# First norm of a pre-norm transformer layer: another order of loads, combined rails and bank emptying, and a share for GpSimd

## The chip, the cores and the metric

One Trainium2 chip, eight cores, each with its own copy of the same program and two of the sixteen sequences; nothing passes between cores. The metric is device microseconds of the slowest core. A core has TensorE (PE, matrix products into PSUM), VectorE (DVE), ScalarE (ACT), GpSimd (POOL), SyncE (SP, which here only issues DMAs), and 16 DMA engines that all queues share. PSUM has eight banks of 128 x 512 float32.

## The reference

```python
x = L0_attn_x_BSE                       # [16, 2048, 1024] float32
x = x + _L0_attn_ref(_layernorm(x), w_q, w_k, w_v, w_o)      # causal, 16 heads of 64
x = x + _L0_ffn_ref(_layernorm(x), rail_maker, rail_up_proj, w_cproj)

def _layernorm(x, axis=-1, eps=1e-5):
    m = jnp.mean(x, axis=axis, keepdims=True)
    v = jnp.var(x, axis=axis, keepdims=True)
    return (x - m) / jnp.sqrt(v + eps)

# _L0_ffn_ref: 64 rails of 16 channels, 4 heads
y = jnp.einsum('btri,hrij->bthrj', xr, rail_maker)
z = jnp.einsum('bthrj,hrkj->bthrk', y, rail_up_proj)
out = gelu(z.reshape(b, t, -1)) @ w_cproj.T
```

The two small products of a rail have nothing between them, so the kernel multiplies `rail_maker` and `rail_up_proj` with each other once, on the chip ("combined rails"), and keeps the result in `rails`.

## The kernel before

Tokens lie along the free dimension, channels on the partitions: `x[:, c, t]` is chunk c (128 channels) of eight. A sequence of 2048 tokens is worked in four spans of 512. For each of its two sequences s the program makes the first norm, then attention over eight pairs of heads p (`step_of`, 40 steps each), then the second norm and the products with `w_cproj` (L546). The order on each engine is written out by hand, one function per engine (`tensor`, `scalar`, `vector`, `gpsimd`, `sync`); engines meet only at semaphores, and each engine takes its instructions strictly in their written order. `Plan` holds the order of the units of the projections; its first nine are K, V, V for each of the spans 0, 1 and 2.

The part around the change is the first norm of sequence 0, spans 20 to 23 in the code (20 + sp). Round sp of it has:

- `sync` (L1020, L1022) issues five constants, then the four spans of x. `gpsimd` (L955 to L967) issues the two inputs of the rails, `makbuf` and `upbuf`, then `wqs`, `wks` and `wvs` of the first two heads. Neither queue waits for anything.
- `vector`: `cast` (L711) makes bfloat16 copies of the eight chunks of the next span, in one instruction; `apply` (L730 `scr<-x,scr`, L738 `ln<-scr`) subtracts the mean and multiplies with rstd, chunk by chunk, with two scratch halves in turn; `variance` (L719); `evacuate` (L758, L760, L763) empties the PSUM banks of the units K, V, V of the span before.
- `scalar`: `square` of the next span (L580), `rstd` (L602 Ln, L604 Exp), `mean` (L595, L596). The first multiplication of a span waits for `rstd`.
- `tensor`: sums over channels with a matrix of ones, "M" (L380) for the mean and "S" (L383) for the squares; then K (L347, eight matmuls of 512 columns, head pair 0) and two V units (L356, 16 matmuls of 256 columns each). K of a span waits for chunk 7 of `ln`. These units use banks 6 and 7 in turn, and each waits until the unit two before is emptied.

Before all that, `tensor` combines the rails: 32 groups of four small matmuls (L435), group G into bank 4 + G % 4, which waits until ScalarE has copied group G - 4 out (L639, `rails<-PS`).

After round three comes the fourth K, one V, SK (the sums of squared keys per head), four Q units, the last V, SQ, BP (a bound for the softmax), all emptied by `vector`, and then the first score matmul (L477). Attention has its own interleaving, which the change does not touch.

```python
for G in range(32):                                    # tensor, L431
    if G >= 4:
        pe.wait_ge(g.rail.sem, g.rail.at(G - 4))
...
for sp in range(4):                                    # vector, L844
    cast(0, 20 + sp, 0, 8)
    if sp:
        for c in range(9):
            apply(0, 19 + sp, c)
        variance(0, 20 + sp, 2 * (sp % 2) + 1)
        for unit in plans[0].pre[3 * sp - 3:3 * sp]:
            evacuate(0, unit, 6 + plans[0].number[unit] % 2)
```

## Time and profile before

| | us |
|---|---|
| median of three runs | 3044.37 (3044.01 to 3048.63) |
| the profiled execution | 3045.05 |
| its span, slowest core (core 2) | 3043.4 |
| spans of all cores | 3033.7 to 3043.4 |
| TensorE busy | 2740.8 (90%) |
| VectorE busy | 1686.0 (55%) |
| ScalarE busy | 1292.2 (42%) |
| GpSimd busy | 208.0 (7%) |
| fourth K to first score | 113.84 to 131.87 |

Busy time of an engine is an average over the whole program and tells little of one stage. The first norm is the first 114 us. In a timeline a row has the start, the time from start to end of a run of like instructions, their engine, line, operation, what they write and read, and in brackets how long the engine was idle ahead of them and what ended that. Matmul durations overlap, so differences of starts tell more than their sums.

### The profile page before, as it was taken

What the parts mean: (1) busy time and instruction counts of PE and PEld (TensorE: products, weight loads), DVE (VectorE), ACT (ScalarE), POOL (GpSimd) and SP (SyncE); (2) the same over time, 40 slices, a digit from 0 to 9 for tenths busy, and PEclk for the clock granted to TensorE, in tenths of its full rate; (3) what the DMA queues carried; (4) which work ended last, traced back from release to release, by engine and by line L of the source; (5) the groups of instructions that cost most, each with busy time, mean ns of one, the idle gap of its engine ahead of it and who ended that gap; (6) DMA issues with size and microseconds to landing.
All of it is one profiled execution on the core that took longest, in us unless ns stands there. A gap on an engine that the chain in (4) does not pass through costs nothing.

```text
span 3043.4 us, 45351 instructions; the slowest of 8 cores (3033.7 to 3043.4 us)
## 1 busy us (share of the span) xinstructions
PE 2740.8 (90%) x14492; PEld 1123.3 (37%) x14752; DVE 1686.0 (55%) x2777; ACT 1292.2 (42%) x1236; POOL 208.0 (7%) x306
## 2 busy tenths in 40 slices
PE   4688888887799999999998999989789999999999
PEld 2332233232344444444443333323234444444444
DVE  4655566447766675756444445444665555454544
ACT  3266666765332323232303777776532232323230
POOL 0010100000111111110020000000000000000001
PEclk8899899989999999999998999999899999999999
DMA  7343543502699999995463110050134444444446
GB/s 158 63 101 67 132 98 84 147 7 77 193 262 274 262 266 270 276 270 185 163 214 42 14 16 8 8 139 1 56 107 141 141 139 152 139 139 140 151 152 208
DMA packets 133968, 415.48 MB, mean 137 GB/s; under 512 B 42096, under 2 KB 58736, under 8 KB 104944
## 3 DMA queue, kind: packets, MB, share of 16 engines
q1 hardware_dynamic: 54928, 277.02, 27.6%
q0 software_dynamic: 78816, 135.55, 20.0%
q8 instruction: 132, 2.16, 0.3%
q14 instruction: 92, 0.75, 0.1%
HBM read 376.09 MB, written 88.08 MB: 153 GB/s over the span
## 4 chain that ended last, share of the span: by engine, by line
PE 79%; issue 7%; DVE 7%; ACT 5%; DMA 2%; DVEq 0%; ACTq 0%; SPq 0%; POOL 0%; POOLq 0%
PE PS L546 51%; PE PS L347 5%; PE PS L501 5%; PE PS L477 5%; PE PS L356 4%; ACT EX L660 3%; PE PS L373 3%; PE PS L424 3%; DVE ln L738 2%; PE PS L515 1%; DMA x<-xt 1%; PE PS L507 1%; PE PS L383 1%; PE PS L380 1%; DVE EX L868 1%
## 5 line engine op out<-in xcount | busy, mean ns | idle before, releaser
L546 PE MATMUL PS<-slot,W 128*128 128x512 bf16 x7004 | 1586.4, 381 | 42.7 <-DVE slot L837 25.7
L546 PEld LDWEIGHTS PS<-slot,W 128*128 128x128 bf16 x7168 | 682.8, 98 | 883.1 <-issue 102.3
L910 DVE TENSOR_TENSOR x<-x,PS 128x512 f32<-128x512 f32 x896 | 611.2, 685 | 687.9 <-PE PS L546 687.4
L634 ACT ACTIVATE slot<-PS 128x2048 bf16<-128x2048 f32 x256 | 480.6, 1877 | 1086.6 <-PE PS L424 1086.5
L660 ACT ACTIVATE EX<-PS,bias 128x1024 bf16<-128x1024 f32 (+3 forms) x640 | 623.1, 983 | 324.7 <-PE PS L477 316.5
L837 DVE TENSOR_TENSOR slot<-slot,slot 128x2048 bf16<-128x2048 bf16 x256 | 311.0, 1218 | 0.4
L501 PE MATMUL PS<-EX,vst 128*64 128x512 bf16 (+3 forms) x1280 | 226.2, 371 | 94.0 <-DVE EX L868 56.1
L477 PE MATMUL PS<-qT,kT 64*128 64x512 bf16 (+3 forms) x1280 | 235.5, 364 | 17.2 <-DVE vst L763 7.6
L875 DVE TENSOR_TENSOR DS<-EX,EX 128x1024 bf16<-128x1024 bf16 x192 | 132.4, 690 | 155.2 <-ACT EX L660 131.3
L347 PE MATMUL PS<-ln,wks 128*128 128x512 bf16 x473 | 150.3, 415 | 47.7 <-DVE ln L738 29.9
L501 PEld LDWEIGHTS PS<-EX,vst 128*64 128x64 bf16 x1280 | 76.4, 108 | 282.0 <-issue 278.4
L356 PE MATMUL PS<-wvs,ln 128*128 128x256 bf16 x1024 | 146.3, 277 | 8.3 <-DVE vst L763 6.9
L373 PE MATMUL PS<-avt,wos 128*128 128x512 bf16 x496 | 130.2, 404 | 23.2 <-DVE x L786 16.1
L347 PE MATMUL PS<-ln,wqs 128*128 128x512 bf16 x482 | 143.5, 396 | 4.0 <-DVE vst L763 1.4
L477 PEld LDWEIGHTS PS<-qT,kT 64*128 64x128 bf16 x1280 | 62.4, 93 | 207.2 <-issue 202.3
L868 DVE TENSOR_TENSOR EX<-EX,masks 128x256 bf16<-128x256 bf16 x256 | 73.8, 289 | 113.6 <-ACT EX L660 112.5
L424 PE MATMUL PS<-ln,rails 32*128 32x512 bf16 x1024 | 101.3, 386 | 17.5 <-ACT slot L634 17.5
L1011 POOL DMA_DIRECT2D y<-x x64 | 34.7, 542 | 1163.6 <-DVE x L910 1161.2
L356 PEld LDWEIGHTS PS<-wvs,ln 128*128 128x128 bf16 x1024 | 89.2, 99 | 57.8 <-issue 42.1
L758 DVE CAST kT<-PS 128x512 bf16<-128x512 f32 x64 | 44.0, 688 | 72.4 <-PE PS L347 71.4
L507 PE MATMUL PS<-EX,ones 128*64 128x512 bf16 (+3 forms) x512 | 83.3, 313 | 0.0
L786 DVE TENSOR_TENSOR x<-x,PS 128x512 f32<-128x512 f32 x64 | 43.3, 685 | 66.4 <-PE PS L373 66.2
(87 smaller groups left out, 1370.2 us busy)
## 6 DMA issues: line engine op xcount, KB each, us to landing
W<-wS SPq DMA_DIRECT2D x224, 1024.0 KB, 6.1
x<-xt SPq DMA_DIRECT2D x12, 2048.0 KB, 26.5
pwf<-wcp POOLq DMA_DIRECT2D x48, 512.0 KB, 9.1
wS<-pwf POOLq DMA_DIRECT2D x48, 512.0 KB, 11.6
wS<-pzf POOLq DMA_DIRECT2D x48, 512.0 KB, 8.2
y<-x POOLq DMA_DIRECT2D x64, 256.0 KB, 4.4
xs<-xt SPq DMA_DIRECT2D x4, 2048.0 KB, 11.0
pwa<-wcp POOLq DMA_DIRECT2D x16, 512.0 KB, 8.3
```

Of the source, the lines that this page charges most:

```text
L347: ins = pe.matmul(out, w[:, j * 128:(j + 1) * 128], ln[:, j, sp * 512:(sp + 1) * 512], start=(j == 0), stop=(j == 7))
L356: ins = pe.matmul(out[:, (j // 8) * 256:(j // 8) * 256 + 256], ln[:, c, t * 128:(t + 1) * 128], wvs[k % 2][:, c * 256:(c + 1) * 256], star ...
L373: ins = pe.matmul(out, wos[ec // 4][:, j * 512 + (ec % 4) * 128:j * 512 + (ec % 4) * 128 + 128], avt[:, j, sp * 512:(sp + 1) * 512], start ...
L424: ins = pe.matmul(bank(4 + t), rails[32 * t:32 * t + 32, G * 128:G * 128 + 128], ln[32 * t:32 * t + 32, grp, sp * 512:(sp + 1) * 512], sta ...
L477: ins = pe.matmul(bank(2 * (n % 2) + h)[:, 0:w], kT[p % 2][64 * h:64 * h + 64, kt * 128:kt * 128 + 128], qT[p % 2][64 * h:64 * h + 64, c0: ...
L501: ins = pe.matmul(bank(4)[64 * h:64 * h + 64, lo:lo + w], vst[(p // 2) % 2][:, vcol + 64 * h:vcol + 64 * h + 64], EX[v % 6][:, 512 * h:512 ...
L546: ins = pe.matmul(bank(e), W[k % 3][:, e * 1024 + j * 128:e * 1024 + j * 128 + 128], op[:, j * 512:(j + 1) * 512], start=(j == 0 and ph in ...
L634: act.activation(slot[where[u][blk]][:, (r % 2) * 2048:(r % 2) * 2048 + 2048], PS[:, 2048:4096], AF.Gelu).then_inc(g.gelu.sem, g.gelu.tick ...
L660: act.activation(EX[n % 6].ap().rearrange("p (h c) -> p h c", h=2)[:, :, 0:w], PS[:, 1024 * (n % 2):1024 * (n % 2) + 1024].rearrange("p (h ...
L837: dve.tensor_tensor(out, a, b, op).then_inc(g.tsum.sem, g.tsum.tick(s, u, name, half))
L875: dve.tensor_tensor(DS[(kt // 2) % 2][:], EX[v % 6][:], EX[(v + 1) % 6][:], ALU.add).then_inc(g.dsum.sem, g.dsum.tick(s, v))
L910: dve.tensor_tensor(to, to, bank(e), ALU.add).then_inc(g.add.sem, g.add.tick(s, u, idx))
```

## The change

In the program for sequence 0, up to attention:

1. `sync` issues span 0 of x first, then the constants, then the other spans. `gpsimd` issues nothing until span 0 has landed (`xl[0]`), then `wqs`, `wks` and `wvs` of the first heads, then `makbuf` and `upbuf`, then the weights of the next heads. `makbuf` gets another place in SBUF.
2. The 32 groups of combined rails no longer stand at the start but behind the units of rounds one, two and three (10, 11 and 11 of them), in banks 4 and 5 in turn: a group waits for the copy of the group two before.
3. The nine units of rounds one to three are emptied by ScalarE (`first_unit`): for K a square and a copy straight from PSUM, for V a copy. VectorE's `evacuate` of them is gone. ScalarE's order in a round becomes square, rstd, mean, three units, copies of rails; in the third round rstd of span 3 is put between the units and the copies.
4. VectorE normalizes chunks 0 to 5 of a span in place of 0 to 7. GpSimd does chunks 6 and 7 (`apply_first`): two subtractions in place in x (they wait for the cast, the square and the mean), then two multiplications into `ln` (they wait for rstd). K waits for both engines. The signal `lng` carries it.

```diff
@@ tensor @@
-                    pe.wait_ge(g.ln.sem, g.ln.at(s, "1", sp, 7)) if s == 0 else pe.wait_ge(g.lnl.sem, 128)
+                    if s == 0:
+                        pe.wait_ge(g.ln.sem, g.ln.at(s, "1", sp, 5))
+                        pe.wait_ge(g.lng.sem, g.lng.at(sp))
+                    else:
+                        pe.wait_ge(g.lnl.sem, 128)
...
-        for G in range(32):
-            if G >= 4:
-                pe.wait_ge(g.rail.sem, g.rail.at(G - 4))
+        def combined(G):
+            if G == 0:
+                pe.wait_ge(g.mk.sem, 16)
+                pe.wait_ge(g.up.sem, 16)
+            if G >= 2:
+                pe.wait_ge(g.rail.sem, g.rail.at(G - 2))
             for t in range(4):
-                ins = pe.matmul(bank(4 + G % 4)[32 * t:32 * t + 32, 0:128],
+                ins = pe.matmul(bank(4 + G % 2)[32 * t:32 * t + 32, 0:128],
...
+                        for G in range((0, 0, 10, 21)[sp], (0, 10, 21, 32)[sp]):
+                            combined(G)
@@ scalar @@
+        def first_unit(unit):
+            out = bank(6 + plans[0].number[unit] % 2)
+            act.wait_ge(g.unit.sem, g.unit.at(0, unit))
+            if unit[0] == "K":
+                cut = slice(unit[2] * 512, (unit[2] + 1) * 512)
+                act.activation(sqk[:, cut], out, AF.Square)
+                act.activation(kT[0][:, cut], out, AF.Copy).then_inc(g.eva.sem, g.eva.tick(0, unit))
+            else:
+                act.activation(vst[0][:, unit[2] * 512:(unit[2] + 1) * 512], out, AF.Copy
+                               ).then_inc(g.eva.sem, g.eva.tick(0, unit))
...
                     mean(0, 20 + sp, 2 * (sp % 2))
-                rstd(0, 23)
+                    if sp:
+                        for unit in plans[0].pre[3 * sp - 3:3 * sp]:
+                            first_unit(unit)
+                        if sp == 3:
+                            rstd(0, 23)
+                        for G in range((0, 0, 10, 21)[sp], (0, 10, 21, 32)[sp]):
+                            act.wait_ge(g.comb.sem, g.comb.at(G))
+                            act.copy(rails[:, G * 128:(G + 1) * 128], bank(4 + G % 2)[:, 0:128]
+                                     ).then_inc(g.rail.sem, g.rail.tick(G))
@@ vector @@
-                        for c in range(9):
+                        for c in range(7):
                             apply(0, 19 + sp, c)
                         variance(0, 20 + sp, 2 * (sp % 2) + 1)
-                        for unit in plans[0].pre[3 * sp - 3:3 * sp]:
-                            evacuate(0, unit, 6 + plans[0].number[unit] % 2)
@@ gpsimd @@
+        def apply_first(sp):
+            cut = slice(sp * 512, (sp + 1) * 512)
+            scr = scr_s[sp % 2]
+            gp.wait_ge(g.cast.sem, g.cast.at(0, 20 + sp, 7))
+            gp.wait_ge(g.square.sem, g.square.at(0, 20 + sp, 7))
+            gp.wait_ge(g.eva.sem, g.eva.at(0, ("M", 20 + sp)))
+            for c in (6, 7):
+                gp.tensor_tensor(x[:, c, cut], x[:, c, cut], scr[:, 0:512], ALU.subtract
+                                 ).then_inc(g.lng.sem, g.lng.tick(sp, c))
+            gp.wait_ge(g.rstd.sem, g.rstd.at(0, 20 + sp))
+            gp.wait_ge(g.unit.sem, g.unit.at(0, ("S", 20 + sp)))
+            gp.wait_ge(g.lng.sem, g.lng.at(sp, 7))
+            for c in (6, 7):
+                gp.tensor_tensor(ln[:, c, cut], x[:, c, cut], scr[:, 512:1024], ALU.mult
+                                 ).then_inc(g.lng.sem, g.lng.tick(sp))
...
-        gp.dma_start(makbuf[:], mkT).then_inc(g.mk.sem, 16)
-        gp.dma_start(upbuf[:], upT).then_inc(g.up.sem, 16)
+        gp.wait_ge(xl[0].sem, 16)
...
+                if s == 0 and p == 0:
+                    gp.dma_start(makbuf[:], mkT).then_inc(g.mk.sem, 16)
+                    gp.dma_start(upbuf[:], upT).then_inc(g.up.sem, 16)
+            if s == 0:
+                for sp in range(4):
+                    apply_first(sp)
```

ScalarE before, from the square of span 1 to the square of span 3 (`slot_47` and `slot_48` hold the squares, `scr_53` and `scr_54` mean and rstd of even and odd spans):

```order
L580 ACTIVATE slot_48<-x 128x4096
L602 ACTIVATE scr_53<-scr_53,eps 128x512
L604 ACTIVATE scr_53<-scr_53 128x512
L595 ACTIVATE scr_54<-PS 128x512
L596 ACTIVATE scr_54<-PS 128x512
L580 ACTIVATE slot_47<-x 128x4096
L602 ACTIVATE scr_54<-scr_54,eps 128x512
L604 ACTIVATE scr_54<-scr_54 128x512
```

ScalarE after, from the mean of span 1 to the mean of span 2:

```order
L610 ACTIVATE scr_54<-PS 128x512
L611 ACTIVATE scr_54<-PS 128x512
L658 ACTIVATE sqk<-PS 128x512
L659 ACTIVATE kT_68<-PS 128x512
L661 ACTIVATE vst_64<-PS 128x512 x2
L679 CAST rails<-PS 128x128 x10
L594 ACTIVATE slot_47<-x 128x4096
L617 ACTIVATE scr_54<-scr_54,eps 128x512
L619 ACTIVATE scr_54<-scr_54 128x512
L610 ACTIVATE scr_53<-PS 128x512
```

Between the mean of span 1 and its rstd (L602, now L617) there stood one square; now four reads of banks of span 0's units and ten copies of rails stand ahead of that square.

GpSimd before, from the program's start to its first wait:

```order
L955 DMA makbuf<-mkT 128x1024
L956 DMA upbuf<-upT 128x4096
L961 DMA wqs_81<-wq 128x8x128
L963 DMA wks_83<-wk 128x8x128
L967 DMA wvs_85<-wv 128x8x256
L961 DMA wqs_82<-wq 128x8x128
```

GpSimd after, from its wait for span 0 to the norm of span 0:

```order
L1006 DMA wqs_81<-wq 128x8x128 [waits s_xl0]
L1008 DMA wks_83<-wk 128x8x128
L1012 DMA wvs_85<-wv 128x8x256
L1015 DMA makbuf<-mkT 128x1024
L1016 DMA upbuf<-upT 128x4096
L1006 DMA wqs_82<-wq 128x8x128
L1008 DMA wks_84<-wk 128x8x128
L1012 DMA wvs_86<-wv 128x8x256
L992 TENSOR_TENSOR x<-x,scr_53 128x512 [waits s_cast,s_square,s_eva]
L992 TENSOR_TENSOR x<-x,scr_53 128x512
L998 TENSOR_TENSOR ln<-x,scr_53 128x512 [waits s_rstd,s_unit,s_lng]
```

The rails have moved behind the first three weights, and the first of all these loads waits for span 0.

## Rows read from the trace of the kernel before

**Rows 1.** Span and mean granted TensorE clock of the slowest core.

```profile
core 2: 3043.4 us, clock 0.966
```

**Rows 2.** TensorE's timeline up to the first score: start, length, instruction, idle before.

```profile
16.19 0.61 PE L435 MATMUL PS<-upbuf,makbuf 32*32 32x128 bf16 x16 [16.19 <-DMA upbuf<-upT]
18.28 5.13 PE L435 MATMUL PS<-upbuf,makbuf 32*32 32x128 bf16 x100 [1.48 <-ACT rails L639]
...
51.45 3.57 PE L347 MATMUL PS<-ln,wks 128*128 128x512 bf16 x8 [6.75 <-DVE ln L738]
54.82 4.74 PE L356 MATMUL PS<-wvs,ln 128*128 128x256 bf16 x32
...
73.50 3.57 PE L347 MATMUL PS<-ln,wks 128*128 128x512 bf16 x8 [5.50 <-DVE ln L738]
76.87 3.97 PE L356 MATMUL PS<-wvs,ln 128*128 128x256 bf16 x32
...
98.07 3.66 PE L356 MATMUL PS<-wvs,ln 128*128 128x256 bf16 x32
113.84 3.19 PE L347 MATMUL PS<-ln,wks 128*128 128x512 bf16 x7 [12.11 <-DVE ln L738]
...
131.87 0.41 PE L477 MATMUL PS<-qT,kT 64*128 64x512 bf16 x2
```

**Rows 3.** Busy time by stage: stretch, PE, PEld, DVE, ACT, POOL, clock, DMA share, GB/s.

```profile
2.00:16.00 14.00, 0.00 (x0) 0.00 (x0) 0.00 (x0) 0.00 (x0) 6.08 (x8) 1.00 0.90 135
60.20:81.50 21.30, 12.42 (x55) 6.30 (x56) 15.49 (x23) 5.94 (x5) 0.00 (x0) 0.76 0.00 0
116.00:122.00 6.00, 5.28 (x30) 2.94 (x29) 2.40 (x4) 0.00 (x0) 0.00 (x0) 0.79 0.96 342
```

**Rows 4.** VectorE's timeline in the first norm.

```profile
25.81 2.29 DVE L711 CAST ln<-x 128x4096 bf16<-128x4096 f32 x1 [24.62 <-DMA x<-xt]
...
41.62 0.69 DVE L738 TENSOR_TENSOR ln<-scr 128x512 bf16<-128x512 f32 x1 [1.68 <-ACT scr L604]
...
60.27 2.28 DVE L711 CAST ln<-x 128x4096 bf16<-128x4096 f32 x1
62.47 1.29 DVE L730 TENSOR_TENSOR scr<-x,scr 128x512 f32<-128x512 f32 x2
...
81.55 2.28 DVE L711 CAST ln<-x 128x4096 bf16<-128x4096 f32 x1
```

**Rows 5.** ScalarE's timeline in the first norm.

```profile
16.57 1.28 ACT L639 ACT_TABLE_LOAD   x1 [16.57 <-PE PS L435]
17.87 5.10 ACT L639 CAST rails<-PS 128x128 bf16<-128x128 f32 x25
...
36.43 3.62 ACT L580 ACTIVATE slot<-x 128x4096 bf16<-128x4096 f32 x1 [3.43 <-DMA x<-xt]
39.96 0.70 ACT L602 ACTIVATE scr<-scr,eps 128x512 f32<-128x512 f32 x1
...
46.34 3.62 ACT L580 ACTIVATE slot<-x 128x4096 bf16<-128x4096 f32 x1 [2.70 <-DMA x<-xt]
```

**Rows 6.** Span 1 in the chain of waits; loads, us from issue to landing.

```profile
4.17 32.18 DMA x<-xt
...
wvs<-wv POOLq DMA_DIRECT2D x1, 512.0 KB, 40.6
...
wks<-wk POOLq DMA_DIRECT2D x1, 256.0 KB, 30.9
...
xs<-xt SPq DMA_DIRECT2D x1, 2048.0 KB, 9.2
```

**Rows 7.** GpSimd's timeline: a memset, and two DMA issues.

```profile
0.50 0.10 POOL L181 MEMSET const-float32-0.0<- 128x1 f32 x1 [0.50 <-issue]
...
4.53 0.92 POOL L967 DMA_DIRECT2D wvs<-wv  x1
...
128.21 0.88 POOL L973 DMA_DIRECT2D wqs<-wq  x1 [120.13 <-PE PS L347]
```

More of the change, by code:

```diff
@@ L44 @@
            "unit", "evd", "eva", "sqd", "selm", "bsq", "bias", "cast", "square", "mean", "var", "lgv", "rstd",
-           "nsub", "ln", "score", "expo", "mask", "dsum", "value", "dmm", "rlog", "rcp", "avt",
+           "nsub", "ln", "lng", "score", "expo", "mask", "dsum", "value", "dmm", "rlog", "rcp", "avt",
            "pld0", "pld1", "psum", "pa0", "pa1", "ps", "wl0", "wl1", "wl2", "prod", "zmm", "gelu", "tsum", "add",
@@ L217, in emit_program @@
     avt = sb("avt", [128, 16384], BF16, O_SLOT).ap().rearrange("p (c t) -> p c t", c=8)
-    makbuf = sb("makbuf", [128, 1024], BF16, O_SLOT + 32768)
+    makbuf = sb("makbuf", [128, 1024], BF16, O_SLOT + 57344)
     upbuf = sb("upbuf", [128, 4096], BF16, O_SLOT + 40960)
@@ L266, in emit_program @@
     plans = [Plan(0), Plan(1)]
+    FIRST = plans[0].pre[0:9]
     where = [{"B21": 5, "B11": 7, "B12": 0, "B22": 1, "T1": 2, "T2": 3, "T3": 0, "T4": 4, "spare": 6}]
@@ L331, in emptied @@
         def emptied(s, unit):
-            sem = g.eva if unit[0] == "M" else g.evd
+            sem = g.eva if unit[0] == "M" or (s == 0 and unit in FIRST) else g.evd
             pe.wait_ge(sem.sem, sem.at(s, unit))
@@ L361, in piece @@
                     pe.wait_ge(g.sqd.sem, g.sqd.at(s, kind[1], p, 3))
+                    if s == 0 and p == 0:
+                        pe.wait_ge(g.eva.sem, g.eva.at(0, FIRST[-1]))
                 ins = pe.matmul(out[32 * j:32 * j + 32, :], ind[:], sqk[:, j * 512:(j + 1) * 512],
@@ L394, in beside @@
                     pe.wait_ge(g.gelu.sem, g.gelu.at(0, 15, 7))
-                else:
-                    pe.wait_ge(g.rail.sem, g.rail.at(31))
             piece(s, unit, j, 6 + i % 2)
@@ L473, in tensor @@
                         pe.wait_ge(g.eva.sem, g.eva.at(0, ("M", 23)))
+                        pe.wait_ge(g.eva.sem, g.eva.at(0, FIRST[-1]))
                     if n % NSTEP == 0:
@@ L491, in tensor @@
                             pe.wait_ge(g.gelu.sem, g.gelu.at(0, 15, 7))
+                        else:
+                            pe.wait_ge(g.rail.sem, g.rail.at(31))
                         if b == 0 and p % 2 == 0:
@@ L589, in mean @@
             if sp >= 22:
-                act.wait_ge(g.ln.sem, g.ln.at(s, sp - 2, 7))
+                act.wait_ge(g.ln.sem, g.ln.at(s, sp - 2, 5))
+                act.wait_ge(g.lng.sem, g.lng.at(sp - 22))
             elif sp >= 20 or sp in (10, 0):
@@ L635, in gelu @@
                            ).then_inc(g.gelu.sem, g.gelu.tick(s, u, r))
-        for G in range(32):
-            act.wait_ge(g.comb.sem, g.comb.at(G))
-            act.copy(rails[:, G * 128:(G + 1) * 128], bank(4 + G % 4)[:, 0:128]).then_inc(g.rail.sem, g.rail.tick(G))
+        def first_unit(unit):
[5 more added lines that the diff above has]
+                act.activation(kT[0][:, cut], out, AF.Copy).then_inc(g.eva.sem, g.eva.tick(0, unit))
+            else:
+                act.activation(vst[0][:, unit[2] * 512:(unit[2] + 1) * 512], out, AF.Copy
+                               ).then_inc(g.eva.sem, g.eva.tick(0, unit))
         act.wait_ge(g.one.sem, 1)
@@ L726, in apply @@
             src, _, _, scr, out = buffers(s, sp)
-            if c < 8:
+            if c < (6 if sp >= 20 else 8):
                 if c >= 2:
@@ L839, in vector @@
         dve.memset(eps[:], 1e-5).then_inc(g.one.sem, 1)
-        dve.wait_ge(g.cst.sem, 80)
         for s in range(2):
@@ L846, in vector @@
                     if sp:
-                        for c in range(9):
+                        for c in range(7):
                             apply(0, 19 + sp, c)
                         variance(0, 20 + sp, 2 * (sp % 2) + 1)
-                        for unit in plans[0].pre[3 * sp - 3:3 * sp]:
-                            evacuate(0, unit, 6 + plans[0].number[unit] % 2)
                     else:
                         variance(0, 20, 1)
-                for c in range(9):
+                for c in range(7):
                     apply(0, 23, c)
@@ L968, in gpsimd @@
                              ).then_inc(wvl[p].sem, wvl[p].land(s, p))
+                if s == 0 and p == 0:
+                    gp.dma_start(makbuf[:], mkT).then_inc(g.mk.sem, 16)
[3 more added lines that the diff above has]
+                    apply_first(sp)
             for p in range(7):
@@ L985, in gpsimd @@
                     if p == 0:
-                        gp.wait_ge(g.ln.sem, g.ln.at(0, 23, 7))
+                        gp.wait_ge(g.ln.sem, g.ln.at(0, 23, 5))
                         load_piece(0)
@@ L1018, in sync @@
     def sync(sy):
-        for dst, src in ((masks, h_mask), (ones, h_ones), (ind, h_ind), (onesf, h_onesf), (sel, h_sel)):
-            sy.dma_start(dst[:], src.ap()).then_inc(g.cst.sem, 16)
         for sp in range(4):
@@ L1023, in sync @@
                          ).then_inc(xl[sp].sem, xl[sp].land("first"))
+            if sp == 0:
+                for dst, src in ((ones, h_ones), (masks, h_mask), (ind, h_ind), (onesf, h_onesf), (sel, h_sel)):
+                    sy.dma_start(dst[:], src.ap()).then_inc(g.cst.sem, 16)
         for s in range(2):
             if s == 0:
-                sy.wait_ge(g.ln.sem, g.ln.at(0, 23, 7))
+                sy.wait_ge(g.ln.sem, g.ln.at(0, 23, 5))
+                sy.wait_ge(g.lng.sem, g.lng.at(3))
                 for k in range(4):
```

2 lines of the change are left out of this document (removed).

## The prediction, made before the changed kernel ran

> **What bounds the kernel now.** I read the span and clock of the cores, then the busy time by stage, then the timelines of TensorE, VectorE, ScalarE and GpSimd and the landings of the loads, up to 132 us. The slowest core spans 3043.4 us at a granted clock of 0.966 [rows 1]. The change touches only what comes before attention, which begins when TensorE issues its first score matmul at 131.87 us [rows 2]; from there the order on every engine is the same. So the question is where that start moves. In the second round (a span of 512 tokens) TensorE is busy 12.4 of 21.3 us and VectorE 15.5 [rows 3]: neither is full, and they wait for each other in turn.
>
> The ring of that round: VectorE casts the next span (60.27, 2.28 us), then makes the 16 operations of this span's norm, from 62.47 on, of 0.69 us each [rows 4]. TensorE waited 5.50 us for the last of them, then does K (3.57) and two V units (3.97), from 73.50 to 80.84 [rows 2]; VectorE empties the last V and casts again at 81.55 [rows 4]. The period is 81.55 - 60.27 = 21.3 us. ScalarE is off this ring: its 3.62 us square of a span, and the two steps that make rstd, lie beside it [rows 5]. The last V units of rounds one, two and three end at 59.56, 80.84 and 101.73 us, the fourth K starts at 113.84, and 18.03 us later the scores start [rows 2].
>
> **The DMA part.** Span 0 is cast at 25.81, on landing; span 1 lands at 4.17 + 32.18 = 36.4, and ScalarE, free for 2.70 us, takes span 2 at 46.34 [rows 4 to 6]: ten us a span. Beside them went the rails (TensorE had waited for upbuf until 16.19 [rows 2]) and the weights: wks took 30.9 us and wvs 40.6 us from issue, wvs issued at 4.53 and landed at 45.1 [rows 6, 7]. One weight load goes along with one span. A load of span size alone (xs) took 9.2 us [rows 6] and moved at 342 GB/s [rows 3]. After the change span 0 is issued first, at about 1.1 us, and GpSimd waits for it: it lands at 10.3 us. GpSimd's weights start to move some 2.5 us later, when a third of span 1 is through. At ten us for a pair that gives spans 1, 2 and 3 at 20, 29 and 37 us, wqs at 22, wks at 32 and wvs at 39 us, its last two us alone. The rails follow: in the 14 us from 2 to 16, 135 GB/s wrote 1.89 MB [rows 3], 1.31 MB of it rails (1024 + 4096 columns of 128 rows in bfloat16); less the start and the part of x, I count 8.5 us. So upbuf lands at 47.5 us, with bounds of 44.5 (all at the rate of [rows 3]) and 51. What span 0 gains, the rails lose, and they are now the last that round one needs.
>
> **The first round.** VectorE casts span 1 from 20.0 to 22.3; ScalarE squares it until 23.6 and has rstd of span 0 at 25.0; six chunks are normalized by 32.1 (ten operations of 0.69 us behind the first multiply at 25.2). K starts then, ends at 36; V waits for wvs (39) and ends at 43.6, with the 4.74 us of two V units in the first round [rows 2]. The ten combined groups need upbuf, at 47.5. The constants behind span 0, ScalarE's 1.28 us table load, now ahead of the first square [rows 5], and the wait of GpSimd's weights end before this and cost nothing; with upbuf at 44.5 their cover would still be a us.
>
> **The new ring.** Here the change puts ScalarE into the ring. Its instructions go in order: three units' banks, ten or eleven combined groups, the square of the next span, and only then rstd of the span that VectorE has to multiply with; before, no unit stood ahead of rstd. So VectorE, with 12 operations in place of 16 and no banks to empty, waits. From the end of a round's last V matmul, T:
> - ScalarE empties that bank: + 0.7.
> - Groups: with four banks a copy went each 0.20 us (25 in 5.10 [rows 5]). Now two banks alternate. The first copy at 17.87 let TensorE's fifth group go at 18.28, 0.41 later; from TensorE's first group at 16.19 to ScalarE's start at 16.57 is 0.38 [rows 2, 5]. So two groups cost 0.79 us and eleven 4.2: + 4.2, with bounds of 2.3 (0.20 each) and 4.8.
> - Square + 3.5 (36.43 to 39.96); rstd and the handover to the multiply + 1.7 (39.96 to 41.62) [rows 4, 5].
> - Ten VectorE operations to the end of chunk 5, 6.9, and 0.1 to TensorE: + 7.0.
> - K and two V: + 7.3 [rows 2].
> The sum is 24.4 us a round, against 21.3: 3.1 us longer, not shorter.
>
> By the clock, with GpSimd's share still left out: the groups go from 47.6 to 51.5; square, rstd and handover take 5.2, the multiplies and handover 7.0, K starts at 63.7; round two ends at 71.0 (before 80.84) and round three at 95.4 (before 101.73). Then rstd of span 3 comes ahead of the groups: 0.7 + 1.7 + 7.0 = 9.4 us, K at 104.8, against 113.84. **The gain without GpSimd's share is 9.0 us**: made at the start and at the last norm (12.1 us before, 9.4 now), with 3.1 given back in round three. The last eleven groups end 6 to 7 us after round three, and their first reader is a value matmul behind attention's start: free. VectorE still empties the fourth K, V and the Q units, so the 18.03 us stay.
>
> **GpSimd's share.** No row shows GpSimd calculating on a tile: it has memsets of one column (0.10 us) and DMA issues of 0.88 to 0.92 us [rows 7]. Its two multiplies of a span wait for the same rstd as VectorE's, and its two subtractions of the next span follow at once, since that span's mean is made right behind rstd. In the windows of 6.9 us where VectorE is on the path GpSimd so has 4, 4 and 2 operations, ten. If both run side by side, each multiply may take 3.4 us and nothing is lost. If one holds up the other, an operation costs VectorE its own length: at least the 0.69 us of VectorE for the same tile [rows 4], at most twice that, 1.38, if two inputs are read one after the other (an estimate from that row). I take 1.0, near GpSimd's longest rows: 10 us. That they meet at all is my choice. VectorE's cast, with one input, passes 4096 columns in 2.28 us, 0.56 ns each; the operation with two inputs needs 0.69 us for 512, over 1.3 ns each [rows 4]. The reading seems to be what limits it, and GpSimd now reads two more tiles beside it. Then the fourth K comes at 114.8 us: **+1.0 us** on the 3045.05 of this execution, which lies 0.7 above the median of 3044.37. The forecast is 3045 us.
>
> Behind this stands the Trainium skill, "SBUF — State Buffer", section "Who interferes with whom": a VectorE instruction with two SBUF inputs contends with a GpSimd instruction that reads SBUF, and the second to issue blocks until the first is done. Its "GPSIMD Engine Reference", section 3.1, gives 4497 ns for a float tensor_tensor of 2048 columns; a quarter, 1.12 us, is an estimate for one operation here, and would make the +1.0 a +2.2. No run here shows either yet.
>
> **The rivals.** *Side by side (B).* The two engines do not disturb each other. For it: a DMA issue of GpSimd takes 0.92 us at 4.53, where VectorE has nothing to do, and 0.88 at 128.21, where it works [rows 7]; against it, these hardly read SBUF. It gives 3044.4 - 9.0 = 3035.4 us; with upbuf at 44.5 or 51, 3032 to 3039.
> *Slower (C).* GpSimd's operation is long, c us, and VectorE is blocked for all of it: the change is -9.0 + 10 c. It breaks even at 0.90 and is slower by over 0.2% from c = 1.51 us; at 1.7 the time is 3052. Against it: 1.51 is over twice VectorE's duration. For it: the start of an instruction on GpSimd has no row.
> *Cheap groups (D).* If a group costs 0.20 us with two banks as well, 21 groups on the path save some 4 us, and the forecast becomes 3041.
> That the change doesn't do what it says is excluded for the order, which is fixed; span 0 may land late. At 16 us it moves the queues by up to 5 us, to 3049.
>
> **How the numbers follow.** A measurement tells about 0.2%, 6.1 us, from no change; the edges are 3038.3 and 3050.5. A, taking turns at 0.7 to 1.4 us, D and late loads included: 0.53, its own range 3039 to 3050. B: 0.28. C: 0.17. Something else: 0.02. Faster: 0.24 of B and 0.03 of A, 0.27. Slower: 0.16 of C and 0.04 of A, 0.20. The same: 0.53. The range takes in B from its middle and C's first part, 3033 to 3052.
>
> **What would show it.** In the changed profile: span 0 cast near 10 us; TensorE's first combined group right on upbuf's landing at 44.5 to 51 us; two groups each 0.8 us; rstd of spans 1 and 2 right behind ScalarE's square, and VectorE idle for over 8 us ahead of its first multiply; 24 us (B) or 28 us (A) between the ends of rounds two and three; GpSimd's operations beside VectorE's unchanged 0.69 us (B), or VectorE's pairs stretched from 1.4 to over 2 us in just these windows (A, C). I am wrong if the first score starts before 120 or after 140 us, or if it is not 18 us behind the fourth K.

## The result, and the profile after

The changed kernel took 3053.93 to 3056.77 us, and its ratio to the kernel before is 1.0032, 95% interval 1.0017 to 1.0047. It is slower by a little more than can be told from no change; the forecast was 3045 us, no change, in a range up to 3052. Some executions of these kernels fall in a slower state, with a lower granted clock on the cores of one die or both, and the times and ratios here are of the others alone.

The profiled execution took 3055.16 us. Its slowest core is core 1, at 3053.6 us; the spans go down to 3042.2. Its span and clock, to be read beside [rows 1]:

```profile
core 1: 3053.6 us, clock 0.960
```

TensorE's timeline of core 1, to be read beside [rows 2] (L353 is K, L362 is V, L443 the combined rails, L489 the scores):

```profile
41.23 3.57 PE L353 MATMUL PS<-ln,wks 128*128 128x512 bf16 x8 [10.19 <-DMA wks<-wk]
44.59 4.69 PE L362 MATMUL PS<-wvs,ln 128*128 128x256 bf16 x32
52.38 0.29 PE L443 MATMUL PS<-upbuf,makbuf 32*32 32x128 bf16 x8 [3.10 <-DMA upbuf<-upT]
53.13 0.40 PE L443 MATMUL PS<-upbuf,makbuf 32*32 32x128 bf16 x8 [0.46 <-ACT rails L679]
53.87 0.46 PE L443 MATMUL PS<-upbuf,makbuf 32*32 32x128 bf16 x8 [0.34 <-ACT rails L679]
...
72.41 3.57 PE L353 MATMUL PS<-ln,wks 128*128 128x512 bf16 x8 [10.38 <-DVE ln L770]
...
80.17 0.29 PE L443 MATMUL PS<-upbuf,makbuf 32*32 32x128 bf16 x8
...
108.12 0.29 PE L443 MATMUL PS<-upbuf,makbuf 32*32 32x128 bf16 x8
...
119.53 3.57 PE L353 MATMUL PS<-ln,wks 128*128 128x512 bf16 x8 [5.62 <-DVE ln L770]
...
138.39 0.39 PE L489 MATMUL PS<-qT,kT 64*128 64x512 bf16 x2
```

The first K comes 10 us earlier than in [rows 2] and still waits for a load; the first group waits for upbuf until 52.38; from there each round takes 28 us (52.38, 80.17, 108.12) against 21.3 before, with ten idle us ahead of K in place of 5.5. The scores start at 138.39 us, where [rows 2] has 131.87. Over the eight cores the first score moved from a mean of 130.1 us (128.8 to 131.9) to 137.2 (135.5 to 138.7), 7.1 us later; the mean span grew by 9.4, from 3038.5 to 3047.9.

The ring shows on ScalarE and VectorE of the same core. ScalarE first, in round two: the last V, the copies, the square, and only then the two steps of rstd (L617, L619).

```profile
80.33 0.60 ACT L661 ACTIVATE vst<-PS 128x512 bf16<-128x512 f32 x1 [1.15 <-PE PS L362]
80.83 0.43 ACT L679 CAST rails<-PS 128x128 bf16<-128x128 f32 x2
...
84.78 3.62 ACT L594 ACTIVATE slot<-x 128x4096 bf16<-128x4096 f32 x1
88.29 0.71 ACT L617 ACTIVATE scr<-scr,eps 128x512 f32<-128x512 f32 x1
89.10 0.63 ACT L619 ACTIVATE scr<-scr 128x512 f32<-128x512 f32 x1
```

VectorE around the norm of span 1; in [rows 4] each such operation took 0.69 us and the wait for rstd was 1.68:

```profile
61.40 0.69 DVE L770 TENSOR_TENSOR ln<-scr 128x512 bf16<-128x512 f32 x1 [19.86 <-ACT scr L619]
62.20 1.57 DVE L762 TENSOR_TENSOR scr<-x,scr 128x512 f32<-128x512 f32 x1
63.69 1.74 DVE L770 TENSOR_TENSOR ln<-scr 128x512 bf16<-128x512 f32 x1
65.96 1.14 DVE L762 TENSOR_TENSOR scr<-x,scr 128x512 f32<-128x512 f32 x1 [0.53 <-DVE ln L770]
67.02 1.74 DVE L770 TENSOR_TENSOR ln<-scr 128x512 bf16<-128x512 f32 x1
68.87 0.69 DVE L762 TENSOR_TENSOR scr<-x,scr 128x512 f32<-128x512 f32 x1
...
89.97 0.69 DVE L770 TENSOR_TENSOR ln<-scr 128x512 bf16<-128x512 f32 x1 [13.51 <-ACT scr L619]
...
110.45 0.69 DVE L770 TENSOR_TENSOR ln<-scr 128x512 bf16<-128x512 f32 x1 [7.70 <-ACT scr L619]
```

GpSimd, with its first load behind the wait for span 0, the time from issue to landing of upbuf, which it issued at 17.26, and its part of the same norm:

```profile
12.75 2.22 POOL L1006 DMA_DIRECT2D wqs<-wq  x1 [12.05 <-DMA x<-xt]
...
upbuf<-upT POOLq DMA_DIRECT2D x1, 1024.0 KB, 35.0
...
61.42 3.46 POOL L998 TENSOR_TENSOR ln<-x,scr 128x512 bf16<-128x512 f32 x2 [28.13 <-ACT scr L619]
64.84 3.37 POOL L992 TENSOR_TENSOR x<-x,scr 128x512 f32<-128x512 f32 x2
```

From 61.4 to 68.2 us GpSimd's four operations lie beside VectorE's, and the four of VectorE that are stretched all start in that time; behind it they take 0.69 us again. The window from first multiply to K is 11.0 us for ten operations.

### The profile page after: what moved, and what is told of

Its sections match the earlier page's. It is cut to its first block, busy times and chain, and to the rows that moved or that the text cites. A ratio compares the mean times of both kernels' runs of the same rounds, so it can differ in the third digit from the quotient of the medians.

```text
span 3053.6 us, 45632 instructions; the slowest of 8 cores (3042.2 to 3053.6 us)
## 1 busy us (share of the span) xinstructions
PE 2780.0 (91%) x14752; PEld 1124.7 (37%) x14752; DVE 1682.7 (55%) x2749; ACT 1299.9 (43%) x1248; POOL 235.2 (8%) x322
## 4 chain that ended last, share of the span: by engine, by line
PE 79%; issue 6%; DVE 6%; ACT 5%; DMA 2%; DVEq 0%; ACTq 0%; POOL 0%; POOLq 0%
PE PS L560 51%; PE PS L353 5%; PE PS L515 5%; PE PS L489 5%; PE PS L362 3%; PE PS L381 3%; PE PS L430 3%; ACT EX L692 3%; DVE ln L770 1%; DMA upbuf<-upT 1%; PE PS L529 1%; PE PS L521 1%; PE PS L388 1%; PE PS L391 1%; DVE EX L897 1%
## 5 line engine op out<-in xcount | busy, mean ns | idle before, releaser
L489 PE MATMUL PS<-qT,kT 64*128 64x512 bf16 (+3 forms) x1280 | 238.6, 369 | 6.1 <-ACT EX L692 5.6
L904 DVE TENSOR_TENSOR DS<-EX,EX 128x1024 bf16<-128x1024 bf16 x192 | 132.3, 689 | 158.4 <-ACT EX L692 131.9
L353 PE MATMUL PS<-ln,wks 128*128 128x512 bf16 x512 | 162.9, 421 | 45.9 <-DVE ln L770 26.6
L362 PE MATMUL PS<-wvs,ln 128*128 128x256 bf16 x1024 | 147.6, 279 | 8.3 <-DVE vst L795 7.0
L381 PE MATMUL PS<-avt,wos 128*128 128x512 bf16 x512 | 132.8, 404 | 21.1 <-DVE x L818 15.7
L353 PE MATMUL PS<-ln,wqs 128*128 128x512 bf16 x512 | 148.9, 396 | 1.5 <-DVE vst L795 1.5
L489 PEld LDWEIGHTS PS<-qT,kT 64*128 64x128 bf16 x1280 | 62.5, 93 | 208.3 <-issue 203.8
L362 PEld LDWEIGHTS PS<-wvs,ln 128*128 128x128 bf16 x1024 | 89.8, 100 | 58.6 <-issue 42.0
L770 DVE TENSOR_TENSOR ln<-scr 128x512 bf16<-128x512 f32 x88 | 67.0, 769 | 45.0 <-ACT scr L619 44.6
```

Of the source, the lines that this page charges most:

```text
L353: ins = pe.matmul(out, w[:, j * 128:(j + 1) * 128], ln[:, j, sp * 512:(sp + 1) * 512], start=(j == 0), stop=(j == 7))
L362: ins = pe.matmul(out[:, (j // 8) * 256:(j // 8) * 256 + 256], ln[:, c, t * 128:(t + 1) * 128], wvs[k % 2][:, c * 256:(c + 1) * 256], star ...
L381: ins = pe.matmul(out, wos[ec // 4][:, j * 512 + (ec % 4) * 128:j * 512 + (ec % 4) * 128 + 128], avt[:, j, sp * 512:(sp + 1) * 512], start ...
L489: ins = pe.matmul(bank(2 * (n % 2) + h)[:, 0:w], kT[p % 2][64 * h:64 * h + 64, kt * 128:kt * 128 + 128], qT[p % 2][64 * h:64 * h + 64, c0: ...
L904: dve.tensor_tensor(DS[(kt // 2) % 2][:], EX[v % 6][:], EX[(v + 1) % 6][:], ALU.add).then_inc(g.dsum.sem, g.dsum.tick(s, v))
```

## The experiments

All kernels in one table. "First group" is TensorE's first combined group, "first score" its first score matmul, both as means over the eight cores of the profiled execution.

| kernel | first group | first score | ratio to before (95%) |
|---|---|---|---|
| before | 15.3 | 130.1 | 1 |
| changed | 51.4 | 137.2 | 1.0032 (1.0017 to 1.0047) |
| x1 no GpSimd share | 51.1 | 135.7 | 1.0037 (1.0023 to 1.0051) |
| x2 factors early | 51.0 | 107.7 | 0.9946 (0.9922 to 0.9970) |
| x3 both | 51.4 | 108.1 | 0.9942 (0.9925 to 0.9958) |
| x4 before, with the share | 15.6 | 127.5 | 0.9999 (0.9988 to 1.0009) |
| x6 loads as before | 59.1 | 144.5 | 1.0052 (1.0036 to 1.0068) |
| x7 no wait for span 0 | 50.7 | 136.0 | 1.0030 (1.0019 to 1.0041) |
| x5 rails loaded first | 56.1 | 141.4 | 1.0044 (1.0027 to 1.0062) |
| x10 first Q weights last | 48.3 | 134.2 | 1.0024 (1.0011 to 1.0037) |
| x8 rails last | 73.4 | 98.0 | 0.9902 (0.9888 to 0.9916) |
| x9 rails last, no wait | 77.4 | 102.1 | 0.9918 (0.9904 to 0.9932) |
| x11 rails last, Q weights last | 71.0 | 95.7 | 0.9892 (0.9875 to 0.9909) |

**GpSimd's share taken out (x1).** VectorE normalizes all eight chunks.

```diff
-            if c < (6 if sp >= 20 else 8):
+            if c < 8:
...
-                        for c in range(7):
+                        for c in range(9):
                             apply(0, 19 + sp, c)
...
-            if s == 0:
-                for sp in range(4):
-                    apply_first(sp)
```

> The changed kernel with GpSimd's share given back: VectorE normalizes all eight chunks, GpSimd only issues DMAs. Theory (the engines take turns, each GpSimd operation in VectorE's window costs it 1.0 us): no VectorE operation of the norm over 0.70 us; its windows from the first multiply to the next TensorE K are 14 operations, 9.8 us, where the changed kernel has 10.9, 10.9 and 9.0 us. So the fourth K comes some 1.5 us earlier, at about 118 us against 119.5, and the time is 1 to 2 us below the changed kernel, about 3055 us, still slower than before. Rival (VectorE's long operations come from something else, such as the DMAs): they stay at 1.6 to 1.75 us, the windows grow to 13 us or more and the fourth K comes after 125 us.

First VectorE and then TensorE of core 1 in this kernel, the second K and the fourth:

```profile
60.62 0.69 DVE L768 TENSOR_TENSOR ln<-scr 128x512 bf16<-128x512 f32 x1 [22.43 <-ACT scr L617]
```

```profile
70.45 3.57 PE L352 MATMUL PS<-ln,wks 128*128 128x512 bf16 x8 [9.77 <-DVE ln L768]
...
117.85 2.72 PE L352 MATMUL PS<-ln,wks 128*128 128x512 bf16 x6 [6.43 <-DVE ln L768]
```

VectorE does 14 operations in 9.8 us (60.62 to 70.45), where with GpSimd's help it needed 11.0 for ten. So the share costs time in this kernel: 1.5 us at the first score, 0.3 of which lies already in the first group. The time itself does not tell the two apart.

**The factors moved ahead (x2, x3).** rstd stands right behind the mean of its own span, ahead of units and copies, and so also ahead of the next span's square, behind which it stood before the change. x3 is x2 and x1 together.

```diff
                     square(0, 20 + sp, 0, 8)
-                    if sp:
-                        rstd(0, 19 + sp)
                     mean(0, 20 + sp, 2 * (sp % 2))
+                    rstd(0, 20 + sp)
...
-                        if sp == 3:
-                            rstd(0, 23)
```

> The changed kernel, with ScalarE making rstd of a span directly behind its mean, ahead of the three units, the copies of rails and the next square. Theory (ScalarE's order puts copies, square and rstd into the ring, and that is where the rounds got longer): VectorE no longer waits 19.9 and 13.5 us for rstd of spans 1 and 2; the second K follows the sums of span 2, near 62 us instead of 72.4, the distance between the ends of rounds two and three falls from 28.0 to about 18 us, the fourth K comes at about 92 us instead of 119.5, the first score near 111 us, and the time is about 3029 us, 15 to 20 us below before. Rival (the round is bound by VectorE beside GpSimd, the order is immaterial): rounds stay at 26 to 28 us, the time within 3 us of the changed kernel.

> The kernel x2 with VectorE normalizing all eight chunks. Theory: with rstd off the ring the norm of a span is mostly hidden; at the last span VectorE has 14 operations (9.8 us) behind rstd against 10 and two turns of GpSimd (9.0), so the fourth K comes about 1 us later than in x2, and the time is within 2 us of it, about 3030 us. If GpSimd's share were worth its quarter of the norm (four operations, 2.8 us a span), x3 would be 3 us or more slower than x2.

ScalarE and TensorE of core 6, the slowest, of x2:

```profile
62.00 0.72 ACT L617 ACTIVATE scr<-scr,eps 128x512 f32<-128x512 f32 x1 [2.24 <-DVEq L751]
62.81 0.63 ACT L619 ACTIVATE scr<-scr 128x512 f32<-128x512 f32 x1
```

```profile
51.09 0.29 PE L443 MATMUL PS<-upbuf,makbuf 32*32 32x128 bf16 x8 [2.22 <-DMA upbuf<-upT]
...
60.75 1.89 PE L353 MATMUL PS<-ln,wks 128*128 128x512 bf16 x8
...
66.51 0.29 PE L443 MATMUL PS<-upbuf,makbuf 32*32 32x128 bf16 x8
...
77.42 1.89 PE L353 MATMUL PS<-ln,wks 128*128 128x512 bf16 x8
```

The ten idle us ahead of K are gone, a round takes 15.4 to 16.7 us, and the first score comes 29.5 us earlier than in the changed kernel (3.3 more than I expected). This shows that the place of one pair of ScalarE instructions made the norm slow: only that pair has moved, and the kernel is 0.5% faster than before. How much of the 29.5 us belongs to the units and copies, and how much to the square (3.62 us), which stood ahead of the pair in the old order too, no run separates. With the factors early GpSimd's share is worth nothing (107.7 and 108.1).

**Only the share, in the kernel before (x4).**

```diff
-            if c < 8:
+            if c < (6 if sp >= 20 else 8):
...
+            if s == 0:
+                for sp in range(4):
+                    apply_first(sp)
```

> The kernel before with GpSimd's share alone: chunks 6 and 7 of each span of the first norm on GpSimd, all else as before. Theory (turns): VectorE's norm of a span goes from 16 operations (10.9 us) to 12 (8.2 us) plus four GpSimd operations of 1.0 us in the same window, 12.2 us; the last span 10.2. So the first score comes 2 to 4 us later than 131.9 us and the time is about 3048 us. Rival (side by side): each span 2.8 us shorter, the first score near 121 us, the time about 3034 us.

The time did not change, but the first score came 2.6 us earlier, where I had expected a loss. GpSimd and VectorE of core 1:

```profile
53.51 2.48 POOL L974 TENSOR_TENSOR ln<-x,scr 128x512 bf16<-128x512 f32 x2 [6.47 <-ACT scr L609]
66.40 3.17 POOL L968 TENSOR_TENSOR x<-x,scr 128x512 f32<-128x512 f32 x2 [10.41 <-ACT scr L601]
```

```profile
66.88 1.57 DVE L735 TENSOR_TENSOR scr<-x,scr 128x512 f32<-128x512 f32 x1
68.37 1.75 DVE L743 TENSOR_TENSOR ln<-scr 128x512 bf16<-128x512 f32 x1
```

In the old order rstd is ready while VectorE is still at other work, so GpSimd's multiplies fall where VectorE does none of its own two-input operations (2.48 us for two), and of rounds two and three only the two subtractions meet it. So the price of an operation does not belong to the operation alone; it is paid only where the two meet.

**The loads put back (x6).** Everything behind the loads is the changed kernel's.

```diff
-        gp.wait_ge(xl[0].sem, 16)
+        gp.dma_start(makbuf[:], mkT).then_inc(g.mk.sem, 16)
+        gp.dma_start(upbuf[:], upT).then_inc(g.up.sem, 16)
...
+        for dst, src in ((masks, h_mask), (ones, h_ones), (ind, h_ind), (onesf, h_onesf), (sel, h_sel)):
+            sy.dma_start(dst[:], src.ap()).then_inc(g.cst.sem, 16)
         for sp in range(4):
```

> The changed kernel with its first part undone: the constants, the rails' matrix and the weights are issued at once and in the old order, with no wait for span 0 of x; everything behind the loads is the changed kernel's. Theory (the loads' order sets the first landings): as in the kernel before, span 0 lands near 25.8 us, span 1 near 36.4, the rails' matrix near 16, the first K weights near 34.6 and the V weights near 45.1; so the first K starts near 52.5 us, the combinations behind it wait for no load, and they come some 8.5 us later than in the changed kernel (52.4 us); the fourth K comes near 128 us, the first score near 147, the time near 3065 us. Rival (every load is over at 58 us in either order, so the order buys nothing): within 2 us of the changed kernel.

First group at 59.1 us, first score at 144.5, a time of 3059.52 to 3065.58 us: 7.3 us behind the changed kernel at the first score and, by the two ratios, some 6 in the time. So the new order of loads is a gain of 7 us, and the other parts together are a loss of 14.4 at the first score (144.5 - 130.1), for the greater part (13.4) two rounds of 28 in place of 21.3.

**What made the rails late (x7, x5, x10).** In x7 the wait for span 0 is gone, in x5 the rails' two loads stand ahead of the weights, in x10 the first Q weights, not wanted before the fourth K, stand behind the rails (with a semaphore of their own for the first K weights).

```diff
@@ x7 @@
-        gp.wait_ge(xl[0].sem, 16)
@@ x5 @@
         gp.wait_ge(xl[0].sem, 16)
+        gp.dma_start(makbuf[:], mkT).then_inc(g.mk.sem, 16)
+        gp.dma_start(upbuf[:], upT).then_inc(g.up.sem, 16)
...
-                if s == 0 and p == 0:
-                    gp.dma_start(makbuf[:], mkT).then_inc(g.mk.sem, 16)
-                    gp.dma_start(upbuf[:], upT).then_inc(g.up.sem, 16)
@@ x10 @@
                     gp.dma_start(upbuf[:], upT).then_inc(g.up.sem, 16)
+                    gp.dma_start(wqs[p].ap().rearrange("p (c n) -> p c n", c=8), wq_r[:, :, p * 128:(p + 1) * 128]
+                                 ).then_inc(wqk[p].sem, wqk[p].land(s, p))
```

> The changed kernel in which GpSimd issues its weights at once instead of behind the landing of span 0; the order of its queue is kept. Theory (the wait leaves GpSimd's queue without packets for some 6 us behind its first issue, and that is what puts the rails' matrix 4.8 us behind my forecast): the weights move from 3 us on beside the spans; the first K weights land near 22 us, the V weights near 32, the rails' matrix near 41 to 47 instead of 52.3, span 0 near 13 to 20 and span 1 near 23 to 36; the combinations start near 48 us with no wait for a load, and the first score and the time come some 4 us earlier than in the changed kernel, near 3052 us. Rival: spans 0 and 1 land later by as much as the weights gain, because packets of the two queues alternate; the first K then waits for the norm of span 1 and the time stays within 1 us of the changed kernel's or goes above it.

> The changed kernel with the two loads of the rails issued right behind the landing of span 0, ahead of the weights, as they stand ahead of them in the kernel before. Theory (what takes 6 us between issue and first packet is the weights' load itself, of 256-byte pieces, whatever stands on the other queue; the rails' load, of 8 KB pieces, starts within 2 us of its issue, as it did with the old order): packets of GpSimd's queue from 15 us on instead of from 18 to 20; the rails' matrix lands near 21 to 23 us, span 1 some 5 us later than now, near 25; the weights follow without a gap, the K weights near 42, the V weights near 46; the combinations no longer wait for a load and start where the V projection ends, near 50.5 us, some 2 us before the changed kernel's 52.4 on core 1. Rival (any load issued while the other queue is busy starts 6 us late): packets from 18 to 20 us, the K weights near 46, the combinations near 54 us, the time above the changed kernel's.

> The changed kernel in which the first Q weights, wanted only behind the fourth K, are issued behind the rails' matrix instead of ahead of the K weights. Theory (the combinations of the first round wait for the rails' matrix because 256 KB that nobody wants yet stand ahead of it): the K weights land where the Q weights did, near 31 us, the V weights near 41, the rails' matrix near 49 to 50 instead of 52.3; the first K starts when span 1 is normed, near 37 us, the combinations near 49.5, and first score and time come some 3 us earlier than in the changed kernel. Rival (total load time is kept and the matrix lands where it did): no difference.

The DMA queues of core 1 in the changed kernel (packets, MB, share of the engines; q1 is SyncE's, q0 GpSimd's), in the stretches 16 to 18, 18 to 20 and 20 to 22 us:

```profile
q1 hardware_dynamic: 316, 0.63, 99.8%
...
q1 hardware_dynamic: 299, 0.59, 96.0%
q0 software_dynamic: 90, 0.02, 11.6%
...
q1 hardware_dynamic: 250, 0.51, 81.6%
q0 software_dynamic: 247, 0.06, 31.5%
```

GpSimd issued at 12.75, and its queue moved nothing until 18: over 5 us, in which SyncE's queue had the engines alone. From 18 to 20 it got only 90 packets through. From 20 us on the packets of the two go one for one, with the shares that they had in the kernel before (core 2, 20 to 22 us):

```profile
q1 hardware_dynamic: 252, 0.51, 82.9%
q0 software_dynamic: 253, 0.06, 30.8%
```

In x5 the first load behind the wait is one of the rails', makbuf, issued at 12.51; the stretches 16 to 18, 18 to 20, and 22 to 24:

```profile
q1 hardware_dynamic: 291, 0.59, 97.8%
...
q1 hardware_dynamic: 200, 0.39, 57.9%
q0 software_dynamic: 84, 0.17, 46.8%
...
q0 software_dynamic: 38, 0.31, 88.3%
q1 hardware_dynamic: 39, 0.08, 14.0%
```

Again nothing before 18 us, so my theory for x5 (the small pieces of the weights take 6 us) fell, and its rival stands: the same start with makbuf's pieces of 2 KB (0.17 MB in 84 packets); upbuf's pieces of 8 KB come behind them (0.31 MB in 38). x10 (13.14, packets from 18 to 20 on) and x11 (11.68, five packets from 16 to 18) start as late. x7 issues at 1.59, without waiting, and has its first six packets between 6 and 8 us. So these 5 to 6 us are no matter of the wait either. In x6, where the constants and not span 0 lead SyncE's queue, GpSimd's first load, issued at 1.58, has packets between 2 and 4 us. What is common to the late ones is that loads of x are queued ahead on the other queue. Why that delays the start and not the share afterwards is open.

For the time: x7 gained only 1.2 us at the first score, where I had expected 4. Its rails came in time (landed at 46.4), but span 1 landed at 27.7 in place of 20.1 and the first K then waited for its norm, until 43.9 on core 1. x5 lost 4.2, since rails packets of 8 KB against 2 KB of x take four fifths of the bytes, and span 1 and the weights pay for it: K waited for the weights until 49.37. x10 gained 3.0, as expected: K at 37.9, the first group at 48.3.

One number holds through changed, x5, x6, x7 and x10: first score minus first group is 85.8, 85.3, 85.4, 85.3 and 85.9 us. Whatever delays the first group delays attention by as much.

**The rails behind round three (x8, x9, x11).** Without GpSimd's share; ScalarE in the order square of the next span, factors, units; all 32 groups behind the third round's units in four banks, two of which the sums have left by then. x9 also drops the wait for span 0, x11 moves the first Q weights as x10 does.

```diff
-                        for G in range((0, 0, 10, 21)[sp], (0, 10, 21, 32)[sp]):
+                        for G in range(0, 32 if sp == 3 else 0):
...
-                ins = pe.matmul(bank(4 + G % 2)[32 * t:32 * t + 32, 0:128],
+                ins = pe.matmul(bank((4, 5, 0, 1)[G % 4])[32 * t:32 * t + 32, 0:128],
...
+                    if sp < 3:
+                        square(0, 21 + sp, 0, 8)
+                    rstd(0, 20 + sp)
```

> The changed kernel without GpSimd's share, with ScalarE's first norm in the order square of the next span, then the factors of this span, then its units, and with all 32 groups of the rails behind the third round, in four PSUM banks instead of two. Theory (a round lasts as long as its projections, its units and the norm; rails and late factors are what stretches it from some 14 to 28 us): second K near 55 us, third near 69, fourth near 81, first score near 99 to 100, the time near 3018 us, some 8 us below the kernel with only the factors moved (3026.1 us) and 0.9% below the kernel before. Rival (the rails cost the same wherever they stand): the first score at 106 to 108 us, the time within 2 us of 3026.

> The kernel with the rails last, in which GpSimd also issues its weights at once instead of behind the landing of span 0. Theory (with the rails' matrix wanted only late, the first K is what waits for a load, the K weights at 41 us): the K weights land near 22 to 26 us, the first K starts when span 1 is normed, near 36 to 39 us, and first score and time come 3 to 6 us earlier than in the kernel with the wait, near 3013 to 3015 us. Rival: spans 0 and 1 land so much later beside the weights that the first K stays at 41 us or later and nothing is gained.

> The kernel with the rails behind the third round and with the first Q weights issued behind the rails' matrix. Theory: the first K no longer waits for its weights (41.4 us on core 1) but for the norm of span 1, near 37 us, and the V projection for its weights near 41; VectorE's chain through the norms of spans 1, 2 and 3, which has no gap but some 2 us before span 3, then sets the rest, so the later rounds and the first score come only some 2 us earlier (first score near 96 us) and the time is near 3014 us, a difference within what the timing can tell. Rival: nothing moves because the V weights, at 44 us, hold the first round as before.

TensorE of core 1 in x8, where 32 groups take 6.5 us in all:

```profile
41.42 3.57 PE L352 MATMUL PS<-ln,wks 128*128 128x512 bf16 x8 [11.70 <-DMA wks<-wk]
...
52.38 1.89 PE L352 MATMUL PS<-ln,wks 128*128 128x512 bf16 x8
...
74.82 5.52 PE L444 MATMUL PS<-upbuf,makbuf 32*32 32x128 bf16 x112 [0.66 <-ACT rails L679]
80.28 3.54 PE L352 MATMUL PS<-ln,wks 128*128 128x512 bf16 x8
```

The first score comes at 98.0 us, 10.1 ahead of x3, the other kernel with early factors and without GpSimd's share, and the ratio is 0.9902 against 0.9942. The place of the rails, the four banks and the square's place changed together here, so what each gave is not shown. x9 is the miss: without the wait spans 0 and 1 land later, the first K waits for the norm until 43.03, and 4.1 us are lost at the first score. So the wait for span 0 is right where the rails are not needed early. x11 starts K at 36.60 and the scores 2.4 us earlier than x8, at 95.7, and is 1.1% faster than the kernel before. Its gain over x8 is seen in the trace and is too small for the timing.

## Why the prediction was wrong

**The step that failed** is "GpSimd's weights start to move some 2.5 us later". The first was issued at 12.75, 0.6 us behind the landing of span 0, but its packets moved only from 18 us on, over 5 us behind issue, where I had 12.8. From there the whole queue was late: wks at 40.9 us in place of 32 (K waited for it until 41.23), wvs at 44.0 in place of 39, and upbuf at 52.3 in place of 47.5, outside the bounds of 44.5 to 51. Span 0 also landed 1.8 us late, at 12.1 for 10.3, and with it the issue; that is 1.8 of the 5.2 us by which the start was late. The 2.5 us had no row behind them, the trace of before had none of a queue that begins beside one already full of x, and my bounds for upbuf varied only the rates, never the start. That the start is at fault more than the rates shows in the windows of the queues: once both ran, they shared as before (250 and 247 packets in 2 us, against 252 and 253). x7, whose queue moved from 6 to 8 us on, had upbuf at 46.4, a us ahead of my forecast. Wqs and wks came 9 us late, wvs 5 and upbuf 4.8, so part was made up behind wks.

**The sum behind it** held. From the first group to the first score I had 47.6 to 132.8 (114.8 + 18.03), 85.2 us; the mean of the cores is 85.8. In detail:
- Two groups 0.79 us: measured 0.74 to 0.81 (52.38, 53.13, 53.87), so rival D, cheap groups, did not occur.
- rstd behind units, copies and square, and VectorE idle ahead of its first multiply: 13.51 and 19.86 us where I had named over 8. x2 shows by taking it away that this is what costs. The step that I had called the mechanism, ScalarE in the ring, was right.
- 28 us a round in the case of taking turns: 27.8 and 27.95.
- GpSimd at 1.0 us an operation: from first multiply to K it is 11.0 us with four (7.0 + 4.0; 61.40 to 72.41) and 9.1 with two (7.0 + 2.1; 110.45 to 119.53). That is the price of case A. Rival B, side by side, is out, and rival C wanted over 1.5 us. That the size came out was luck: I took 1.0 near the length of GpSimd's DMA issues, which say nothing of its arithmetic, and its own operation takes 1.24 us alone and 1.7 beside VectorE's.
- Fourth K to first score: 18.9 for 18.03, 0.8 more.

The Trainium skill's "SBUF — State Buffer", section "Who interferes with whom", has a VectorE instruction with two SBUF inputs and a GpSimd instruction that reads SBUF contend, the second waiting for the first. The rows agree as to who meets whom: VectorE's two-input operations go from 0.69 to 1.57 and 1.74 us, GpSimd's pair from 2.48 to 3.4. As to how, they show 1.0 us lost on VectorE for each of GpSimd's operations, not its whole 1.24: two of each take some 3.4 us together, where one after the other they would take 3.9 (2 x 1.24 + 2 x 0.69). So they overlap in part; whether they share or one waits for part of the other, durations alone do not show.

**The sum in time.** The fourth K was to come at 114.8 us and came at 119.53 on core 1: 4.7 late, all of it from upbuf (4.8). With 0.8 of the tail that is 5.5 us at the first score. I had worked on core 2, which of all cores started its scores last (131.87; mean 130.1), and so set a start that only one core had. By the means the start moved by +7.1 us: the 1.0 of the forecast, 1.7 for that choice of core (131.87 - 130.14), 3.8 for the first group (51.4 for 47.6) and 0.6 from there on. The other 2.4 us of mean span lie behind the first score, a term that I had put at nothing because the order there is the same. So the late load is the largest miss, but not the whole of it: in x10 the first group came at 48.3, 0.7 from the forecast, and the ratio was still 1.0024. Behind the first score the kernels after the change, all eleven and the changed one, took 2908 to 2912 us by their means, the changed one 2910.7, x1 2910.7 and x4, in the old order, 2911.2; the profiled execution of before took 2908.3. No part of the change goes with it; x9's 2908.5 lies beside the kernel before, and each figure is one execution. I leave it open.

**Where the expected gain went.** The loads gave 7 us (x6); GpSimd took 1.5 of them back (x1); and ScalarE's new order, with rstd behind a round's units and copies, cost the rest and more: 28 against 21.3 us in two rounds. I had given the chance of "slower" nearly all to GpSimd, as rival C; its largest part came from a load, which I had treated as a bound inside case A.

## What to carry to other kernels

When work moves to an idle engine, look at what stands behind it in that engine's queue. ScalarE was free for the rails and the banks, but the two 0.7 us instructions that VectorE waits for stood behind them, and taking them ahead was worth 30 us at the first score. A load that was issued beside a full queue here began over 5 us behind its issue; put the loads in the order in which they are wanted, and leave none that is wanted late ahead of one that is wanted first. A share for GpSimd did not help where its operations met VectorE's two-input operations (x1), and gained 2.6 us where most of its multiplies did not (x4).

## What the runs showed of the hardware

- A queue that begins while the other has loads of x outstanding moved its first packet 5 to 6 us after issue (issued at 12.75 and 12.51, moving from 18 to 20; issued at 1.59, moving from 6 to 8), and within 2.5 us where only small constants led the other queue (x6, issued at 1.58, moving from 2 to 4). Once both moved, packets alternated one for one (250 to 247 in 2 us), so the queue with larger pieces took the bytes: 8 KB against 2 KB gave 0.31 to 0.08 MB in 2 us.
- GpSimd's issue of a DMA took 2.22 us while VectorE's one-input cast of 4096 columns ran, against 0.91 otherwise; the cast beside its two-input operations took 3.51 us, against 2.29. The issue took 2.21 in x1 too, where GpSimd has no share in the norm, so the cast alone goes with it; in x7 the same load, issued at 1.59 with VectorE idle, took 1.04. That the cast is the cause was not tried.
- K of eight matmuls took 3.57 us at a granted clock of 0.50 (1.2 GHz) behind an idle time of 11.70 us, and 1.89 at 1.00 (2.4 GHz) behind eleven us of work. The two rows stand in the fence of x8; these are the stretches 41.4 to 44.8 and 52.4 to 54.1 of the same core, with TensorE's busy time, clock, DMA share and GB/s:

```profile
41.40:44.80 3.40, 3.38 (x9) 0.50 1.09 173
52.40:54.10 1.70, 1.70 (x9) 1.00 1.30 145
```

Where TensorE does not idle ahead of K, a faster round so has a second gain, which no sum of mine had: in x8 K and the first V of round two took 3.6 us together (52.38 to 56.02), as much as K alone at the lower clock. Not every round has it: behind 3.48 idle us the third K of x8 took 3.37 us again.
